# A fused attention and feed-forward layer on eight cores: another order of the query pairs, split activation stores, and a last group taken bank by bank

**Trace summary.** One profiled execution on the slowest core, in us unless ns is written; L12 is line 12 of the kernel. 1 busy time (PEld: TensorE's weight loads), 2 busy tenths in 40 slices (PEclk: granted clock), 3 DMA queues, 4 the chain that ended last, 5 costly groups with the idle time before them and its releaser, 6 DMA issues.

```text
span 2425.7 us, 29447 instructions; the slowest of 8 cores (2407.7 to 2425.7 us)
## 1 busy us (share of the span) xinstructions
PE 2256.8 (93%) x10738; PEld 1033.7 (43%) x10880; DVE 1108.2 (46%) x1427; ACT 709.0 (29%) x691; POOL 452.7 (19%) x495
## 2 busy tenths in 40 slices
PE   4999988888899999999999669999999999999996
PEld 2555533333344444444444224444444444443442
DVE  3778755656565655455554216520033111243333
ACT  2333234446455555555555120000010000010110
POOL 0000000001343434343444200000012000022221
PEclk7999999999999999999999879999999999999998
DMA  8333312334988889888888772473347232456552
GB/s 200 128 134 125 85 48 70 96 91 103 208 188 214 183 218 192 211 194 209 196 208 206 139 195 98 137 255 125 134 163 219 92 151 70 171 172 222 178 178 77
DMA packets 168589, 381.03 MB, mean 157 GB/s; under 512 B 11136, under 2 KB 119680, under 8 KB 151680
## 3 DMA queue, kind: packets, MB, share of 16 engines
q1 hardware_dynamic: 130080, 247.48, 29.7%
q0 software_dynamic: 37648, 131.10, 28.3%
q10 hardware_dynamic: 720, 0.57, 0.1%
HBM read 339.26 MB, written 127.93 MB: 193 GB/s over the span
## 4 chain that ended last, share of the span: by engine, by line
PE 79%; DVE 8%; DMA 7%; issue 4%; ACT 1%; POOL 0%; SPq 0%; DVEq 0%; ACTq 0%; POOLq 0%
PE psB L414 14%; PE psA L475 9%; PE psA L414 9%; PE psC L414 9%; PE psB L475 9%; PE psC L475 8%; PE psM L475 5%; PE ps_k L328 4%; PE ps_v L338 4%; PE psN L475 4%; DMA y<-r 2%; DMA r<-aS 2%; DMA r<-wv_cm 1%; DVE r L651 1%; PE ps_tr L297 1%
## 5 line engine op out<-in xcount | busy, mean ns | idle before, releaser
L414 PE MATMUL psB<-r 128*128 128x512 bf16 x1883 | 446.6, 386 | 5.3 <-DVE r L618 2.5
L414 PE MATMUL psC<-r 128*128 128x512 bf16 x1253 | 291.7, 382 | 7.8 <-DVE r L626 6.2
L475 PE MATMUL psA<-r 128*128 128x512 fp8e4 (+1 forms) x1115 | 255.3, 382 | 44.0 <-DMA r<-aS 43.5
L414 PE MATMUL psA<-r 128*128 128x512 bf16 x1255 | 289.9, 379 | 2.2 <-DVE r L651 0.9
L414 PEld LDWEIGHTS psB<-r 128*128 128x128 bf16 x1920 | 189.9, 99 | 236.6 <-issue 19.2
L475 PE MATMUL psB<-r 128*128 128x512 fp8e4 (+1 forms) x1116 | 252.9, 379 | 0.2
L475 PE MATMUL psC<-r 128*128 128x512 fp8e4 (+1 forms) x1116 | 252.9, 379 | 0.2
L962 ACT ACTIVATE r<-r,os_bc 128x512 f32<-128x512 f32 x64 | 46.1, 722 | 599.3 <-DVE r L757 599.3
L414 PEld LDWEIGHTS psC<-r 128*128 128x128 bf16 x1280 | 126.1, 99 | 161.7 <-issue 14.2
L414 PEld LDWEIGHTS psA<-r 128*128 128x128 bf16 x1280 | 124.5, 98 | 148.3 <-issue 0.3
L475 PEld LDWEIGHTS psA<-r 128*128 128x128 bf16 x1120 | 110.4, 99 | 178.5 <-issue 48.8
(11 more groups left out here) (118 smaller groups left out, 2349.7 us busy)
## 6 DMA issues: line engine op xcount, KB each, us to landing
r<-hS SPq DMA_DIRECT2D x56, 1024.0 KB, 5.0
hS<-r SPq DMA_DIRECT2D x32, 1536.0 KB, 11.1
r<-dn_pre POOLq DMA_DIRECT2D x64, 512.0 KB, 7.9
r<-up_pre POOLq DMA_DIRECT2D x64, 512.0 KB, 8.4
wS<-r SPq DMA_DIRECT2D x32, 896.0 KB, 8.8
r<-wS SPq DMA_DIRECT2D x28, 1024.0 KB, 7.3
r<-x_own SPq DMA_DIRECT2D x16, 1024.0 KB, 6.0
r<-x_oth SPq DMA_DIRECT2D x16, 1024.0 KB, 4.9
```

Of the source, the lines that this page charges most:

```text
L414: mm = e.matmul(CHAIN[p][:, j * 512:(j + 1) * 512], w[:, c * 128:(c + 1) * 128], x[:, c * 1024 + j * 512:c * 1024 + (j + 1) * 512], start= ...
L475: mm = e.matmul(BK[b], hr[h % 4][:, c * 512 + tt * 128:c * 512 + (tt + 1) * 128], w[:, c * 1024 + piece * 512:c * 1024 + (piece + 1) * 512 ...
```

**Starting point.**

| | before |
|---|---|
| time, median of 3 | 2427.97 us (2425.31 to 2451.33) |
| profiled execution, its time | 2427.2 us |
| its span, slowest of 8 cores | 2425.7 us (2407.7 to 2425.7) |
| busy: TensorE / VectorE / ScalarE / GpSimd | 2256.8 / 1108.2 / 709.0 / 452.7 us |
| idle of TensorE ahead of banks psM and psN in the last stage | 9.0 and 5.0 us |
| eviction of one bank by VectorE (128x512) | 689 ns |
| silu of one bank (128x512) | 722 ns |

**Reference program.**

```python
def reference(x, Wq, bq, Wk, bk, Wv, bv, Wo, up_weight, down_weight, up_scale, down_scale, output_scale):
    # x: (4, 4096, 2048) f32; 16 heads, 4 key/value heads, head size 128; hidden 8192
    xn = layernorm(x)
    sq, sk = elu(xn @ Wq.T + bq) + 1, elu(xn @ Wk.T + bk) + 1     # key heads shared by 4 query heads
    v = xn @ Wv.T + bv
    kv, k_sum = einsum('bhsd,bhse->bhde', sk, v), sk.sum(axis=2)
    attn = einsum('bhsd,bhde->bhse', sq, kv) / (einsum('bhsd,bhd->bhs', sq, k_sum)[..., None] + 1e-6)
    s = attn.reshape(b, s, 2048) @ Wo.T
    hidden = relu((xn @ sign(up_weight).T) * up_scale)
    out = (hidden @ sign(down_weight).T) * down_scale * output_scale
    return x + s * silu(out)
```

**Change tried.** It touches five places. The order of the query pairs: norm products stand behind earlier blocks, VectorE makes the next pair's weight sums and the first `sq` of a pair before the second sum of the chain, its `h_sums` are split in two, and ScalarE's `exp_q` and `recip` change places. The activation store of 12 blocks becomes one of 4 and one of 8, with a semaphore each. Loads of the output weights: the second waits for the last pair's last product, the third and the fourth for the first two groups of the output products; their sums move back accordingly. The first activation tile is read ahead of the last pair's first store, into a tile that is free one pair earlier. In the last group, each bank takes its four tiles in a row; the gate has eight buffers in place of four, and the stores of y are issued by ScalarE.

```diff
-NSLOT = {10: 0, 11: 1, 13: 2, 0: 3, 2: 4, 3: 5, 5: 6, 6: 7}
-MSLOT = {11: 0, 12: 1, 0: 2, 1: 3, 3: 4, 4: 5, 6: 6, 7: 7}
+NSLOT = {8: 0, 9: 1, 12: 2, 13: 3, 1: 4, 2: 5, 4: 6, 5: 7}
+MSLOT = {10: 0, 11: 1, 0: 2, 1: 3, 3: 4, 4: 5, 6: 6, 7: 7}
...
-        hr = [part(r1, k, 8 * KB, BF16) for k in (0, 28, 42, 14)]
+        hr = [part(r1, k, 8 * KB, BF16) for k in (28, 0, 42, 14)]
...
# TensorE, last stage
+                    if stage == 1 and k == 13:
+                        for b in range(8):
+                            bank_free(stage, pi, tq, b)
+                            for kt in range(n_kt):
+                                if b == 0:
+                                    e.wait_ge(h_in[(h0 + kt) % 4], 16 * ((h0 + kt) // 4 + 1))
+                                w = second_operand(stage, pi, tq, kt)
+                                mm = bank_product(b, h0 + kt, w, kt == 0, kt == n_kt - 1)
+                            mm.then_inc(mm2_s, 1)
+                        continue
...
# VectorE, one pair
                 if old is not None:
+                    sq(old, 2)
                     attn_mult(old, 2)
-                    sq(old, 2)
+                    sq(old, 3)
                     attn_mult(old, 3)
-                    sq(old, 3)
...
                 if old is not None:
                     attn_mult(old, 4)
                     attn_mult(old, 5)
+                if g < NQ - 1:
+                    w_sums(g + 1)
+                if g < NQ:
+                    sq(g, 0)
+                if old is not None:
                     attn_mult(old, 6)
                 u3(g)
                 if old is not None:
                     attn_mult(old, 7)
-                    h_sums(old)
-                if g + 1 < NPAIR:
+                    h_sums_first(old)
+                if NQ < g < NPAIR - 1:
+                    w_sums(g + 1)
+                c22(g)
+                if old is not None:
+                    h_sums_second(old)
+                if NQ - 1 <= g <= NQ:
                     w_sums(g + 1)
                 if g < NQ:
-                    sq(g, 0)
-                    c22(g)
                     attn_mult(g, 0)
-                    c21(g)
+                    sq(g, 1)
+                c21(g)
+                if g < NQ:
                     attn_mult(g, 1)
-                    sq(g, 1)
-                    c12(g)
...
+                c12(g)
...
# VectorE, gate
-                    if n >= 4:
-                        e.wait_ge(y_out[k], 16 * (n // 4))
-                    e.tensor_tensor(t_g[k], bank, acc, ALU.add).then_inc(t1_s, 1)
+                    if n >= 8:
+                        e.wait_ge(y_out[n % 8], 16 * (n // 8))
+                    e.tensor_tensor(t_g[n % 8], bank, acc, ALU.add).then_inc(t1_s, 1)
...
# ScalarE, one query pair
-                    exp_q(g, 1)
                     recip(g, 0)
                     recip(g, 1)
+                    exp_q(g, 1)
+                    recip(g, 2)
                     exp_q(g, 2)
-                    recip(g, 2)
-                    exp_q(g, 3)
...
# ScalarE, gate
+                        if n >= 3:
+                            y_store(n - 3)
...
# GpSimd, loads of the output weights
-                e.wait_ge(p_s[["p1", "p2", "p5", "p3"][i]], NPAIR)
+                if i == 0:
+                    e.wait_ge(p_s["p1"], NPAIR)
+                elif i == 1:
+                    e.wait_ge(p_s["p3"], NPAIR)
+                else:
+                    e.wait_ge(mm2_s, 8 * (i - 1))
...
# SyncE, stores and first activation loads
+            for g in range(NPAIR):
+                if J0 + 2 <= g <= J0 + NJ + 1:
+                    job_store(g - 2 - J0)
+                if g >= 1:
+                    blocks_store(g - 1)
+                    sums_store(g - 1)
+                if g == NPAIR - 1:
+                    h_load(0)
+                a11_store(g)
+                if g == NPAIR - 1:
+                    h_load(1)
+            blocks_store(NPAIR - 1)
+            sums_store(NPAIR - 1)
+            h_load(2)
+            h_load(3)
```

More of the change, by code:

```diff
@@ L143, in hst @@
             return part(r1, 57 + 2 * HPOS[name], 2 * KB, BF16)
-        hst_rest = part(r1, 59, 12 * KB, BF16)
+        hst_blocks = part(r1, 59, 4 * KB, BF16)
+        hst_sums = part(r1, 63, 8 * KB, BF16)
         a11 = [part(r1, 71, 2 * KB, BF16), part(r1, 89, 2 * KB, BF16)]
@@ L165, in build @@
         s_ld = [part(r0, 56 + i, KB, BF16) for i in range(4)]
-        t_g = [part(r0, 80 + 2 * i, 2 * KB, F32) for i in range(4)]
+        t_g = ([part(r0, 80 + 2 * i, 2 * KB, F32) for i in range(4)] +
+               [part(r1, 81 + 2 * i, 2 * KB, F32) for i in range(4)])
         x_ld = [part(r0, 88 + 2 * i, 2 * KB, F32) for i in range(4)]
@@ L233, in build @@
         a11_out = [sem(f"a11_out{i}") for i in range(2)]
-        hst_out = sem("hst_out")
+        blk_out = sem("blk_out")
+        sum_out = sem("sum_out")
         j_in = sem("j_in")
@@ L258, in build @@
         yadd_s = sem("yadd_s")
-        y_out = [sem(f"y_out{i}") for i in range(4)]
+        y_out = [sem(f"y_out{i}") for i in range(8)]
         def xn_dst(st):
@@ L401, in attention_slots @@
                     if block in slots:
-                        of = g if block >= 10 else g - 1
+                        of = g if block >= 8 else g - 1
                         if 0 <= of < NQ:
@@ L450, in bank_free @@
                     e.wait_ge(t1_s, EMIT[name] * 16 + bt * 8 + b + 1)
-            for stage in range(2):
[L453 to L485, removed]
@@ new lines, in second_operand @@
+            def second_operand(stage, pi, tq, kt):
+                p = PROD2[pi]
+                if stage == 0:
+                    if tq == 0:
+                        if p in ("p1", "p2", "p3"):
+                            e.wait_ge(wo_in[WOPOS[p]], 64)
+                        else:
+                            e.wait_ge(wot_s, dict(p5=4, p6=8, p7=12, p4=16)[p])
+                    return wo_b[WOPOS[p]]
+                i = pi * 4 + kt
+                if tq == 0:
+                    e.wait_ge(wd_in[i % 8], 16 * (i // 8 + 1))
+                return wd[i % 8]
@@ new lines, in bank_product @@
+            def bank_product(b, h, w, first, final):
+                tt, piece = b // 2, b % 2
+                for c in range(8):
+                    mm = e.matmul(
+                        BK[b],
+                        hr[h % 4][:, c * 512 + tt * 128:c * 512 + (tt + 1) * 128],
+                        w[:, c * 1024 + piece * 512:c * 1024 + (piece + 1) * 512],
+                        start=(first and c == 0), stop=(final and c == 7))
+                return mm
+            for stage in range(2):
+                n_kt = KT[stage]
+                for k in range(14):
+                    pi, tq = k // 2, k % 2
+                    h0 = k * n_kt + stage * NHO
+                    if stage == 1 and k == 13:
[8 more added lines that the diff above has]
+                        continue
+                    for kt in range(n_kt):
+                        h = h0 + kt
+                        e.wait_ge(h_in[h % 4], 16 * (h // 4 + 1))
+                        w = second_operand(stage, pi, tq, kt)
+                        for b in range(8):
+                            if kt == 0:
+                                bank_free(stage, pi, tq, b)
+                            mm = bank_product(b, h, w, kt == 0, kt == n_kt - 1)
+                            if kt == n_kt - 1:
+                                mm.then_inc(mm2_s, 1)
+                            elif b == 7:
+                                mm.then_inc(hused_s, 1)
@@ L591, in w_sums, with h_sums_first @@
                                 ALU.subtract).then_inc(ws_s, 1)
-            def h_sums(g):
+            def h_sums_first(g):
                 if g < NQ:
@@ L598, in h_sums @@
                 if g >= 1:
-                    e.wait_ge(hst_out, 16 * g)
+                    e.wait_ge(sum_out, 16 * g)
                 e.tensor_tensor(hst("s3"), a11[g % 2], hst("a21"),
@@ L603, in h_sums, with h_sums_second @@
                                 ALU.add).then_inc(hsum_s, 1)
+            def h_sums_second(g):
                 e.wait_ge(hsum_s, 4 * g + 2)
@@ L660, in attn_mult @@
                 if r == 2 and g >= 1:
-                    e.wait_ge(hst_out, 16 * g)
+                    e.wait_ge(blk_out, 16 * g)
+                    e.wait_ge(hsum_s, 4 * g)
                 e.tensor_tensor(attn_dst(n), PM[:, :], rec[n % 2], ALU.mult).then_inc(attn_s, 1)
@@ L667, in vector_program @@
                 if old is not None:
+                    sq(old, 2)
                     attn_mult(old, 2)
-                    sq(old, 2)
+                    sq(old, 3)
                     attn_mult(old, 3)
-                    sq(old, 3)
                 elif g > NQ:
-                    h_sums(g - 1)
+                    h_sums_first(g - 1)
+                    h_sums_second(g - 1)
                 u2(g)
@@ L690, in vector_program @@
```

(85 more changed lines are left out.)

**Outcome.** Faster: a run takes 3.5% less time than it did.

The changed kernel took 2347.44 us (median of 4 runs, 2346.49 us the shortest) against 2428.51 us for the kernel before in the same comparison: about 81 us less, and a ratio of 0.9645 with a 95% interval of 0.9573 to 0.9718. The ratios here are not quotients of the two medians: they leave out executions in a slower state, as one of these four was with 2533.95 us.

A forecast was written before the change was run, and what follows sets the result against it. The prediction took TensorE to bound the kernel, so only its idle time and slow clock could be won. Its terms 38 + 40 + 8 + 9 = 95 us gave 2428 - 95 = 2333 us, range 2308 to 2368 us.

The forecast's parts named there:

- the query pairs: Query pairs: VectorE's new order, with `sq` ahead of four of eight sums, wins 40 of 55 us lost.
- The output weights: Start of the output weights: earlier activation tile and spread weight loads cut TensorE's 43.5 us wait to about 5, winning 38.
- The end: Behind the last matmul: working bank by bank leaves only the last bank's five steps and its store, winning 8 us.
- The gate's buffers: Ahead of psM and psN: eight gate buffers take most of the 14 us of TensorE idle time, winning 9 us.
- The other way out: Rival: VectorE stalls 8 us per pair, late weights stop third output product 40 us: 2477 us; over 1% slower: 0.02.

**Why the prediction was right, and where its terms were off.**

**The main cause.** TensorE bounds this kernel, and half of the 81 us come from the query pairs: 297.4 us before, 255.9 us after, with the granted clock up from 0.94 to 0.99, a mean of its two levels of 1.2 and 2.4 GHz. Some 14 of these 41.5 us are TensorE's busy time (255.85 to 241.81 us), the rest is idle time. TensorE had waited 33.6 us there for one VectorE step, the operand `sq` of the norm product, and that wait is now 1.2 us. The prediction gave 40 us; 41.5 us were measured. With VectorE's new order put alone into the kernel before, the time fell by about 28 us (ratio 0.9886, interval 0.9871 to 0.9902) and the query pairs to 265.5 to 273.4 us on the eight cores, so that order carries most of it. The 10 to 17 us from there to 255.9 come with the earlier blocks of the products and ScalarE's new order, which no run parted; joining the split store again left the query pairs at 256.2 us.

**The size was right, the reason too narrow.** The prediction said that `sq` stood behind eight sums and that its new place, ahead of four of them, wins the time. With that one step put ahead of all eight sums in the kernel before, nothing was won (ratio 1.0005), and a wait of 38.7 us for ScalarE stood where 33.6 us had been. The eight sums delayed two steps: `sq`, and behind it `c22`, the step that ends a product's bank. In the pair read ScalarE idled 9.13 us for `c22` before it freed the bank that the next norm product needed. The time was won with VectorE's whole new order, in which `sq` stands ahead of four of the sums and `c22` ahead of two. That order also moves other steps of VectorE, which were not tried apart.

**The output weights: 38 us forecast, 15.8 us measured.** Here a step of the prediction failed: with the activation tile issued about 14 us earlier and three of the four weight loads spread over the first products, the wait of 43.5 us was to fall to about 5 us, and nothing was counted for what comes behind it. The first wait did fall, from 43.5 to 6.65 us. But TensorE then stopped for 11.1 us ahead of the second product and for 4.6 us ahead of the third. After the waits of 6.65 and 11.1 us its next 16 matmuls took 6.54 and 6.12 us against 3.62 us at the full clock, and the products took 217.1 us in place of 195.9 us. The cause is the volume of the loads: with half of them left out the products followed without a gap in 196.6 us, and the kernel took about 27 us less. With only the third activation tile issued earlier, the time stayed (2348.57 us), and a wait of 23.6 us came for copies that themselves wait for stores. The prediction moved the transfers in time and did not add up their bytes. Together they fill the DMA engines: the share was 1.04 in the gap before, and after it was 1.10 in the rest of the gap and 1.00 to 1.02 until the 11.1 us wait ended.

The Trainium skill says, in "DMA: Bandwidth & Descriptors", section "Issuing engines are not separate DMA queues", that transfers started by different engines run on the same 16 DMA engines and interleave. The trace agrees: tiles of 1 MB read by SyncE took up to 41.5 us to land beside GpSimd's weight loads, where tiles of the same size in the down projection took 4.8 us (median). The Trainium skill's page "TensorE: Matmul & The Clock Gate", section "HAM oscillation — how this bites in real kernels", has a wait for a transfer throttle TensorE, so that the next tile starts cold; the 6.54 us after the 6.65 us wait agree with it.

**The end: 8 us forecast, 14.0 us measured.** The stretch behind the last matmul fell from 21.3 to 7.3 us. With the stores of y put back on GpSimd it was 14.4 us, so the bank order, with the eight buffers, gave 6.9 us, near the forecast 8. The other 7.1 us came from the queue of the stores, which the prediction didn't count: an instruction named DRAIN, with which GpSimd's program ends, took 8.96 us from the last store on, and with the stores on ScalarE it is over long before the end. The prediction also took all eight banks' gating to follow the last matmul. VectorE made 18 steps there before, four per bank, so between four and five banks' worth followed.

**The gate's buffers: 9 us forecast.** The down projection fell by 12.5 us on the slowest core. TensorE's idle time ahead of banks psM and psN, 9.0 and 5.0 us before, is 0.3 and 0.0 us after, as forecast, and 3.5 us of a new wait came in that projection for an activation tile. VectorE's step that empties a bank had waited 27.5 us there, in 12 places, for stores of y to free a buffer; after the change it never did. The buffers were not tried alone. The store queue is not the cause, since with the stores on GpSimd that wait stayed away and the projection took 781.1 us on the slowest core, against 791.9 us before.

**The forecast that came out close.** 2333 us were forecast and 2347 us measured, and part of that closeness is luck, because errors cancelled. The forecast was 22 us too high for the output weights and 11 us too low in the other three terms together (41.5 for 40, 14.0 for 8, 12.5 for 9). The slowest core also lost 5.4 us in the up projection, which no term covers. The other way out was a stall of VectorE of 8 us in each pair on the next pair's weights, and a stop of 40 us ahead of the third output product for late weight loads. Neither came: the query pairs got shorter, and the third product waited 4.6 us.

**What to carry to other kernels.**

When one wait is the largest, look at what the same queue of steps delays next before you move a single step: moved alone, it handed its 33.6 us on to the next wait. When a transfer holds TensorE up, add up the bytes in flight around it first; issued earlier and spread out, the same bytes came back as waits in the products behind. And the stretch behind the last matmul has two parts, the steps of the last tile and the way its store leaves, and each was worth 7 us here. So look at which engine's program ends last, and with what.

**What was not expected of the hardware.**

With the stores of y issued by GpSimd up to the end, the kernel ended 7.1 us later behind its last matmul than with ScalarE issuing them. The last piece on the chain of waits and the span's end show it, first of the changed kernel, then of the same kernel with the stores on GpSimd:

```profile
2342.85 0.69 DVE r L767
```

```profile
2342.87 0.56 POOLq L1261
```

The first span ends at 2346.2 us, 2.7 us behind the end of its piece; the second at 2352.1 us, 8.7 us behind (2352.1 - 2342.87 - 0.56). The transfers themselves hardly differ: from issue to landing they took at least 2.3 us from ScalarE and 2.6 us from GpSimd. What fills the rest is an instruction named DRAIN, with which GpSimd's program ends (line, engine, count, shortest, median and longest in ns, first and last start), again of the changed kernel and then with the stores on GpSimd:

```profile
L1263 POOLq DRAIN  x1: 4577/4577/4577, 2322.3 to 2322.3; - x1
```

```profile
L1261 POOLq DRAIN  x1: 8956/8956/8956, 2342.9 to 2342.9; - x1
```

With the stores on GpSimd it begins together with the last store and ends at 2351.8 us, 0.2 us ahead of the span's end; it took 8.96 us on all eight cores. In the changed kernel GpSimd's last transfer is a load, its DRAIN is over at 2326.9 us, and the span ends 0.3 us behind the landing of ScalarE's last store. The kernel before ends with such a DRAIN of 7.98 us too. What a DRAIN waits for after its last store has landed, the profile doesn't show, and that stays open.

The Trainium skill's "DMA: Bandwidth & Descriptors", section "Specifications", gives about 1 us to the first byte for GpSimd's path and about 0.6 us for ScalarE's. By that page the difference would be an estimated 0.4 us, which fits the landing times and not the 7.1 us.
